# A block's work spread over all five groups of an iteration, and TensorE's sums tied to the ring additions of two groups back

## The chip, the cores and the metric

The kernel runs on one core of one Trainium2 chip. The time is device microseconds of that core for one launch; of several runs the median counts. TensorE is PE in the rows below, VectorE is DVE, ScalarE is ACT, GpSimd is POOL, and SyncE is SP.

## The reference

The layer normalises each node's row, gates it with a ReLU, sends it along typed edges, averages per node and type, and adds a residual. There are 6,250 nodes of 128 features, 106,250 edges sorted by target, among them one edge from each node to itself, and 8 types.

```python
def _L0_gnn_ref(x, W, W_root, bias, edge_index, edge_type):
    x_j = x[src]
    out = x @ W_root + bias
    for r in range(num_rels):
        m = (edge_type == r).astype(x.dtype)
        msg = x_j @ W[r] * m[:, None]
        agg = jax.ops.segment_sum(msg, dst, num_segments=n)
        cnt = jax.ops.segment_sum(m, dst, num_segments=n)
        out = out + agg / jnp.maximum(cnt, 1.0)[:, None]
    return out
h = jnp.maximum(_layernorm(x, axis=-1), 0.0)
x = x + _L0_gnn_ref(h, L0_gnn_W, L0_gnn_W_root, L0_gnn_bias, edge_index, edge_type_8)
```

## The kernel before

The kernel first normalises all rows and stores them as a table `h_table` in HBM. Then GpSimd fetches source rows: one indirect DMA (L501) brings the 128 rows that one tile of edges needs into a slot of `hg`. There are 801 tiles, three to a group, five groups to an iteration, 54 iterations. The slots hold ten groups, so GpSimd waits before a group for TensorE's sums of the group ten back (`group_summed`).

For each tile VectorE writes a one-hot matrix `onehot` of (type, node) against a window of nodes (L1016; 104, 160 or 184 columns). TensorE multiplies the fetched rows by it, sums the tiles of a group in one of five PSUM banks `acc` (L1488), counts the edges (L1492) and adds a flag of 1024 per self edge (L1495). VectorE adds the finished bank of two groups back to `ring`, an SBUF ring of sums and counts for the nodes in work (`add_group`, L1030). Its 580 columns hold five blocks of 116 nodes; every fifth block the overhang of the ring is folded back (L1040).

A block `b` is taken up two iterations after its own. Its steps are: TensorE transposes the block's own rows into PSUM, `ownT` (`own_transpose`, L1504). VectorE makes `blk`, in two halves of four types each: one operation (L1065) masks the own rows by the flag into `own_part`, a second (L1071) adds the ring's sums. ScalarE copies `ownT` to `hT` (L624). TensorE transposes the counts (L1511), ScalarE copies them and clears the ring's columns (L633, L642), and VectorE makes the inverse counts (L1076, L1081, L1088). TensorE multiplies `blk` by the eight weights (`relations`, L1522) into two banks `fin`, and `hT` by the root weight (`root_of`, L1529, L1530). VectorE adds the root product (L1103, term 0) and eight scaled products (L1113, terms 1 to 8) to `x_all`, and SyncE stores the rows. The semaphores `z_low`, `z_high` and `z_root` say that types 0 to 3, types 4 to 7 and the root product are ready, and `blk_made` counts the halves of `blk`.

Every engine's order is written out by hand in its `iteration`, group by group (`q` from 0 to 4). Before, the own transpose stands in group 2, both halves of `blk` and the counts in group 3, types 0 to 2 in group 4, type 3 and the root product in group 0 of the next iteration and types 4 to 7 in its group 1. VectorE's inverse counts stand in the next iteration's group 1 and the terms in its groups 2 to 4, three to a group. The last four blocks are done in a tail of their own (`end`).

`own_part` is one PSUM area, used by both halves in turn, so the second half waits until the first is added:

```python
own_part = fin[:, 0, 0:R // 2 * BLK].rearrange("p (r n) -> p r n", r=R // 2)
```

## Time and profile before

| what | value |
|---|---|
| median of 3 runs | 1033.27 us (1031.82 to 1034.36) |
| time of the profiled execution | 1032.6 us |
| its span in the profile | 1030.9 us |
| busy: TensorE | 770.9 us, 75% |
| busy: VectorE | 710.8 us, 69% |
| busy: GpSimd | 768.6 us, 75% |
| mean granted clock of TensorE | 0.801 of full speed |

The span runs from the first instruction to the end of the last; 1.7 us of the execution lie around it. A row of a timeline begins with start and length in microseconds. What stands in square brackets at its end is the idle time of that engine before the row and what ended it; "issue" is time in which the engine waited for nothing that the profile shows.

### The profile page before, as it was taken

Reading aid. Unit: us, or ns where it says so; the run is one execution under the profiler, and the core shown is the slowest. Engines: PE = TensorE matmul, PEld = TensorE weight load, DVE = VectorE, ACT = ScalarE, POOL = GpSimd, SP = SyncE. Lnnn points to the kernel's source line nnn. Section 1 sums busy time; section 2 is a strip of 40 time slices with the busy share of each in tenths; the row PEclk is TensorE's granted clock in tenths of the full one; section 3 lists DMA queues with packets and bytes.
Section 4 is the critical chain, followed back from the end, with each engine's and each line's share of the span. In section 5 each row is a group of like instructions: output and inputs, shape, how many; then the busy total and the mean of one; then the engine's idle time right before and its main releaser. Section 6 shows DMA issues by size and latency. Waiting matters only on the chain.

```text
span 1030.9 us, 15406 instructions
## 1 busy us (share of the span) xinstructions
PE 770.9 (75%) x4350; PEld 604.3 (59%) x4350; DVE 710.8 (69%) x2296; ACT 423.7 (41%) x877; POOL 768.6 (75%) x820
## 2 busy tenths in 40 slices
PE   0476778768777777787787787787777878878787
PEld 0365666656566665565565565565655656656666
DVE  7797988778777665665666656656656666666575
ACT  8882434234334243243343342442433423424323
POOL 7777777777777777777777777777777777777772
PEclk9996887786879878878768778678787687786779
DMA  9693222212222222222222222222222222222221
GB/s 286 182 223 81 60 54 56 55 54 56 56 58 57 56 56 56 55 57 56 54 59 54 57 56 54 59 54 57 56 57 54 59 55 57 56 56 56 57 56 34
DMA packets 51609, 71.44 MB, mean 69 GB/s; under 512 B 13843, under 2 KB 36662, under 8 KB 51526
## 3 DMA queue, kind: packets, MB, share of 16 engines
q0 software_dynamic: 25632, 52.55, 19.5%
q1 hardware_dynamic: 25894, 17.90, 6.7%
q8 instruction: 38, 0.62, 0.3%
q14 instruction: 45, 0.37, 0.1%
HBM read 63.99 MB, written 6.40 MB: 68 GB/s over the span
## 4 chain that ended last, share of the span: by engine, by line
POOL 60%; issue 20%; DVE 8%; PE 4%; DMA 2%; SPq 2%; DVEq 0%; ACT 0%; POOLq 0%; ACTq 0%
POOL hg L501 60%; PE acc L1488 2%; SPq L418 2%; DVE onehot L1016 2%; DVE ring L1030 1%; DMA hg<-h_table,src_i 1%; DVE x_all L1113 1%; PE fin L1615 1%; DVE fin L1065 1%; DMA x_all<-in_x 1%; DVE blk L1071 1%; PE zp L1625 0%; PE acc L1492 0%; DVE blk L1275 0%; DVE blk L1272 0%
## 5 line engine op out<-in xcount | busy, mean ns | idle before, releaser
L501 POOL DMA_INDIRECT hg<-h_table,src_i x777 | 743.1, 956 | 237.7 <-issue 232.5
L1488 PE MATMUL acc<-onehot,hg 128*128 128x104 f32 (+2 forms) x1602 | 475.3, 399 | 205.4 <-DMA hg<-h_table,src_i 172.1
L1488 PEld LDWEIGHTS acc<-onehot,hg 128*128 128x128 f32 x1602 | 309.6, 241 | 317.7 <-issue 203.8
L1016 DVE TENSOR_SCALAR onehot<-iota,key_f 128x104 f32<-128x104 f32 (+2 forms) x801 | 230.1, 306 | 10.9 <-issue 2.3
L1492 PE MATMUL acc<-onehot,ones_bf 128*128 128x104 bf16 (+2 forms) x801 | 218.9, 273 | 0.0
L1030 DVE TENSOR_TENSOR ring<-ring,acc 128x512 f32 x267 | 180.7, 677 | 50.1 <-PE acc L1495 49.7
L624 ACT ACTIVATE hT<-zp 128x116 f32<-128x116 f32 x50 | 13.4, 267 | 451.6 <-DVE fin L1065 451.6
L1113 DVE SCALAR_TENSOR_TENSOR x_all<-fin,inv,x_all 116x128 f32<-116x128 f32 x400 | 137.0, 343 | 23.9 <-PE fin L1522 23.2
L1522 PE MATMUL fin<-w_sb,blk 128*116 128x128 f32 x800 | 145.4, 328 | 0.0
L614 ACT ACTIVATE loop_far<-iota,loop_key 96x256 f32<-96x256 f32 x267 | 134.1, 502 | 14.7 <-ACT loophot L617 0.7
L617 ACT ACTIVATE loophot<-loop_far,ones 96x256 bf16<-96x256 f32 x267 | 135.6, 508 | 8.7
L1522 PEld LDWEIGHTS fin<-w_sb,blk 128*116 128x116 f32 x800 | 132.3, 233 | 0.7
L1065 DVE SCALAR_TENSOR_TENSOR fin<-ring,zp 128x464 f32<-128x464 f32 x100 | 64.5, 645 | 86.3 <-PE zp L1504 84.6
L1492 PEld LDWEIGHTS acc<-onehot,ones_bf 128*128 128x128 bf16 x801 | 101.9, 127 | 0.0
L642 ACT ACTIVATE ring<-zeros 128x928 f32<-128x928 f32 x100 | 91.9, 966 | 0.0
L1103 DVE TENSOR_TENSOR x_all<-zp,x_all 116x128 f32<-116x128 f32 x50 | 14.5, 290 | 109.2 <-PE zp L1530 102.6
L1495 PE MATMUL acc<-loophot,flags_bf 96*128 96x256 bf16 x267 | 87.8, 329 | 0.9 <-ACT loophot L617 0.9
L1071 DVE TENSOR_TENSOR blk<-ring,fin 128x464 f32<-128x464 f32 x100 | 63.7, 637 | 10.3
L1511 PEld LDWEIGHTS zp<-ident,ring 1*116 1x116 f32 x400 | 41.4, 198 | 28.0 <-issue 28.0
L1511 PE MATMUL zp<-ident,ring 1*116 1x1 f32 x400 | 45.4, 230 | 11.3 <-ACT hT L624 11.3
L1495 PEld LDWEIGHTS acc<-loophot,flags_bf 96*128 96x128 bf16 x267 | 31.6, 118 | 26.9 <-issue 13.4
L633 ACT ACTIVATE cnt<-zp 116x8 f32<-116x8 f32 x50 | 8.8, 175 | 76.1 <-PE zp L1511 76.0
(147 smaller groups left out, 370.7 us busy)
## 6 DMA issues: line engine op xcount, KB each, us to landing
hg<-h_table,src_i POOLq DMA_INDIRECT x777, 2.5
out<-x_all SPq DMA_DIRECT2D x53, 58.0 KB
x_all<-in_x SPq DMA_DIRECT2D x7, 384.0 KB, 7.2
h_table<-h_all SPq DMA_DIRECT2D x7, 384.0 KB
h_all<-h_table SPq DMA_DIRECT2D x5, 504.0 KB
x_all<-in_x SPq DMA_DIRECT2D x5, 504.0 KB
w_sb<-in_L_gnn_W SPq DMA_DIRECT2D x1, 512.0 KB
h_all<-h_table SPq DMA_DIRECT2D x1, 448.0 KB
```

The costliest lines, as they stand in the source:

```text
L501: nc.gpsimd.indirect_dma_start(out=hg[:, slot_of(t), :], out_offset=None, in_=x if g < XG else table, in_offset=bass.IndirectOffsetOnAxis( ...
L614: nc.scalar.activation(loop_far[:, :], iota[0:GT * SLOTS, :], ACT.Abs, bias=loop_key[:, bass.ds(g, 1)], scale=-1.0).then_inc(loop_far_read ...
L617: nc.scalar.activation(loophot[:, q, :], loop_far[:, :], ACT.Relu, bias=ones[0:GT * SLOTS, 0:1], scale=-1.0).then_inc(loophot_ready, 1)
L642: nc.scalar.activation(ring[:, a, :, slot], zeros[:, :].rearrange("p (r n) -> p r n", r=R), ACT.Copy).then_inc(slot_clear, 1)
L1016: nc.vector.tensor_scalar(onehot[:, t, 0:(e - a) * R].rearrange("p (r n) -> p r n", r=R), by_node[:, :, a:e], key_f[:, bass.ds(i * IT + t, ...
L1030: nc.vector.tensor_tensor(ring[:, :, :, at], ring[:, :, :, at], acc[:, q, :, :].rearrange("p a (r n) -> p a r n", r=R), ALU.add).then_inc( ...
L1113: nc.vector.scalar_tensor_tensor(out=x_b, in0=fin[0:BLK, r // (R // 2), at:at + F], scalar=inv[:, r:r + 1], in1=x_b, op0=ALU.mult, op1=ALU ...
L1488: nc.tensor.matmul(both[:, 0, :, a:e], hg[:, slot, :], hot.rearrange("p (r n) -> p r n", r=R), start=(j == 0), stop=(j == n - 1), skip_gro ...
L1492: nc.tensor.matmul(both[:, 1, :, a:e], ones_bf[:, :], halves, start=False, stop=False, skip_group_check=True)
L1495: nc.tensor.matmul(acc[:, q, 1, :], flags_bf[:, :], loophot[:, q, :], start=False, stop=True, skip_group_check=True).then_inc(group_summed, 1)
L1511: last = nc.tensor.transpose(cntT[:, r:r + 1], ring[0:1, 1, r, at:at + BLK], ident[0:1, 0:1])
L1522: last = nc.tensor.matmul(fin[0:BLK, r // (R // 2), at:at + F], blk[:, r, :], w_sb[:, r, :], start=True, stop=True)
```

## The change

`own_part` becomes two areas, one in each bank of `fin`, and VectorE's mask reads the own rows from `hT` in SBUF, which ScalarE copies first, and no longer from `ownT` in PSUM. The steps of a block are put into other groups: the own transpose and its copy into group 0, the counts into group 2, the first half of `blk` into VectorE's group 2 and the second into group 3, the root product and types 0 and 1 into TensorE's group 3, types 2 and 3 into group 4, types 4 and 5 into the next iteration's group 0 and types 6 and 7 into its group 1. VectorE makes the inverse counts and term 0 in group 4 of the block's own iteration, and terms 1 to 8 two by two in groups 0 to 3 of the next. ScalarE clears the ring's columns in group 3. TensorE's wait at the head of a group's sums changes from the addition of five groups back to that of two groups back, and it holds from the third group of the program on; the tail begins with the steps that are left over.

```diff
...
         zp = pb("zp", [P, 512])
-        own_part = fin[:, 0, 0:R // 2 * BLK].rearrange("p (r n) -> p r n", r=R // 2)
+        own_part = [fin[:, half, 0:R // 2 * BLK].rearrange("p (r n) -> p r n", r=R // 2) for half in range(2)]
         cntT = zp[0:BLK, P:P + R]
...
                     act.wait_ge(z_root, b)
-                act.wait_ge(own_part_made, 2 * b + 2)
+                    act.wait_ge(own_part_made, 2 * b)
+                act.wait_ge(own_T, b + 1)
                 nc.scalar.activation(hT[:, :], ownT, ACT.Copy).then_inc(own_sb, 1)
...
                     if b is not None:
+                        if q == 0:
+                            own_to_sbuf(b)
+                        if q == 2:
+                            counts_to_sbuf(b)
                         if q == 3:
-                            own_to_sbuf(b)
-                        if q == 4:
-                            counts_to_sbuf(b)
                             clear(b, slot, 1)
...
-            def make_block(b):
+            def make_half(b, half):
                 slot = bass.ds((b % RING) * BLK, BLK)
-                dve.wait_ge(own_T, b + 1)
-                for half, z_done in ((0, z_low), (1, z_high)):
-                    rs = slice(half * (R // 2), (half + 1) * (R // 2))
-                    if half == 0 and not static(b):
+                rs = slice(half * (R // 2), (half + 1) * (R // 2))
+                if half == 0:
+                    dve.wait_ge(own_sb, b + 1)
+                    if not static(b):
                         dve.wait_ge(term_added, terms_before(b - 1) + R // 2 + 1)
-                    if half == 1:
-                        dve.wait_ge(blk_made, 2 * b + 1)
-                    nc.vector.scalar_tensor_tensor(out=own_part, in0=ring[:, 1, rs, slot], scalar=LOOP_FLAG / 2,
-                                                   in1=ownT.unsqueeze(1).to_broadcast([P, R // 2, BLK]),
-                                                   op0=ALU.is_ge, op1=ALU.mult).then_inc(own_part_made, 1)
-                    if not static(b):
-                        dve.wait_ge(z_done, b)
-                    dve.wait_ge(own_part_made, 2 * b + half + 1)
-                    nc.vector.tensor_tensor(blk[:, rs, :], ring[:, 0, rs, slot], own_part, ALU.add).then_inc(blk_made, 1)
+                elif not static(b):
+                    dve.wait_ge(y_ready, b)
+                nc.vector.scalar_tensor_tensor(out=own_part[half], in0=ring[:, 1, rs, slot], scalar=LOOP_FLAG / 2,
+                                               in1=hT[:, :].unsqueeze(1).to_broadcast([P, R // 2, BLK]),
+                                               op0=ALU.is_ge, op1=ALU.mult).then_inc(own_part_made, 1)
+                if not static(b):
+                    dve.wait_ge((z_low, z_high)[half], b)
+                dve.wait_ge(own_part_made, 2 * b + half + 1)
+                nc.vector.tensor_tensor(blk[:, rs, :], ring[:, 0, rs, slot], own_part[half], ALU.add).then_inc(blk_made, 1)
...
                     between = []
-                    if done is not None:
-                        if q == 1:
-                            between = inverse_counts(done)
-                        if q >= 2:
-                            between = add_terms(done, range((q - 2) * 3, (q - 1) * 3))
+                    if done is not None and q < 4:
+                        between = add_terms(done, range(2 * q + 1, 2 * q + 3))
+                    if b is not None and q == 4:
+                        between = inverse_counts(b) + add_terms(b, range(0, 1))
                     if tiles_in(i, q):
...
                         finish_sums(b, min(i * GROUPS, GALL) if isinstance(i, int) else i * GROUPS)
-                    if q == 3 and b is not None:
-                        make_block(b)
+                    if q in (2, 3) and b is not None:
+                        make_half(b, q - 2)
                     if part_at(i, q, 0, 0) is not None:
...
                 at, at_last = places_of(ENDI), places_of(ITERS - 1, 0, GALL + 2 - (ITERS - 1) * GROUPS)
-                onehots(ENDI, 0, GT, inverse_counts(b0 - 1))
+                onehots(ENDI, 0, GT, add_terms(b0 - 1, range(1, 3)))
                 add_group(EARLY - 2, 3, at[0])
-                onehots(ENDI, 1, GT, add_terms(b0 - 1, range(0, 3)))
+                onehots(ENDI, 1, GT, add_terms(b0 - 1, range(3, 5)))
                 add_group(EARLY - 1, 4, at[1])
...
                 finish_sums(b1, EARLY)
-                in_turn(add_terms(b0 - 1, range(3, ADDS)))
+                in_turn(add_terms(b0 - 1, range(5, ADDS)))
                 make_last_block(b0)
...
                 g = i * GROUPS + q
-                if not static(i):
-                    pe.wait_ge(group_added, g - GROUPS + 1)
+                if not isinstance(g, int) or g >= 2:
+                    pe.wait_ge(group_added, g - 1)
                 both = acc[:, q, :, :].rearrange("p a (r n) -> p a r n", r=R)
...
-                if r0 == 0 and done is None:
+                if r0 == 0:
+                    pe.wait_ge(blk_made, 2 * b + 1)
+                if r0 == R // 2:
                     pe.wait_ge(blk_made, 2 * b + 2)
-                if not static(b) and r0 == R // 2:
-                    pe.wait_ge(y_ready, b)
                 for r in range(r0, r1):
...
                     if q == 0 and done is not None:
-                        relations(done, R // 2 - 1, R // 2, z_low)
-                        root_of(done)
+                        relations(done, R // 2, R - 2, None)
                     if q == 1 and done is not None:
-                        relations(done, R // 2, R, z_high)
+                        relations(done, R - 2, R, z_high)
                     if b is not None:
+                        if q == 0:
+                            own_transpose(b)
                         if q == 2:
-                            own_transpose(b)
+                            count_transposes(b)
                         if q == 3:
-                            count_transposes(b)
+                            root_of(b)
+                            relations(b, 0, 2, None)
                         if q == 4:
-                            relations(b, 0, R // 2 - 1, None)
+                            relations(b, 2, R // 2, z_low)
                     if static(i, STATICS - 2) and q == 1:
...
                 b0, b1, b2, b3 = TAILB
-                relations(b0 - 1, R // 2 - 1, R // 2, z_low)
-                root_of(b0 - 1)
                 relations(b0 - 1, R // 2, R, z_high)
...
```

VectorE, the end of group 3 of an iteration in the middle of the program (L1016 is the one-hot, L1030 the addition to the ring, L1065 the mask, L1071 the sum into `blk`), before:

```order
L1016 TENSOR_SCALAR onehot<-iota,key_f 128x184
L1113 SCALAR_TENSOR_TENSOR x_all<-fin,inv,x_all 116x128 [waits term_added,z_high]
L1030 ISA [waits group_summed,group_added]
L1030 TENSOR_TENSOR ring<-ring,acc 128x16x32
L1065 SCALAR_TENSOR_TENSOR fin<-ring,zp 128x464 [waits term_added,own_T]
L1071 TENSOR_TENSOR blk<-ring,fin 128x464 [waits own_part_made,z_low]
L1065 SCALAR_TENSOR_TENSOR fin<-ring,zp 128x464 [waits blk_made]
L1071 TENSOR_TENSOR blk<-ring,fin 128x464 [waits own_part_made,z_high]
```

The same engine in the changed kernel, the whole of group 2 of such an iteration (line numbers are 2 higher; group 3 is alike, with terms 7 and 8 and the other half):

```order
L1018 TENSOR_SCALAR onehot<-iota,key_f 128x104 [waits group_added]
L1115 SCALAR_TENSOR_TENSOR x_all<-fin,inv,x_all 116x128 [waits term_added,z_high]
L1018 TENSOR_SCALAR onehot<-iota,key_f 128x160
L1115 SCALAR_TENSOR_TENSOR x_all<-fin,inv,x_all 116x128 [waits term_added]
L1018 TENSOR_SCALAR onehot<-iota,key_f 128x184
L1032 ISA [waits group_summed,group_added,slot_clear]
L1032 TENSOR_TENSOR ring<-ring,acc 128x16x32
L1067 SCALAR_TENSOR_TENSOR fin<-ring,hT 128x464 [waits term_added,own_sb]
L1073 TENSOR_TENSOR blk<-ring,fin 128x464 [waits own_part_made,z_low]
```

One half stands in each of two groups now, and the mask takes its second operand from `hT` where it took it from `zp`, the PSUM bank that holds `ownT`.

TensorE, the sums of the program's third group, before:

```order
L1488 MATMUL acc<-onehot,hg 128x8x13 [waits t_h_ready,onehot_ready]
L1492 MATMUL acc<-onehot,ones_bf 128x8x13
L1488 MATMUL acc<-onehot,hg 128x8x20 [waits t_h_ready,onehot_ready]
L1492 MATMUL acc<-onehot,ones_bf 128x8x20
L1488 MATMUL acc<-onehot,hg 128x8x23 [waits t_h_ready,onehot_ready]
```

The same place in the changed kernel (line numbers are 1 higher):

```order
L1489 MATMUL acc<-onehot,hg 128x8x13 [waits t_h_ready,onehot_ready,group_added]
L1493 MATMUL acc<-onehot,ones_bf 128x8x13
L1489 MATMUL acc<-onehot,hg 128x8x20 [waits t_h_ready,onehot_ready]
L1493 MATMUL acc<-onehot,ones_bf 128x8x20
L1489 MATMUL acc<-onehot,hg 128x8x23 [waits t_h_ready,onehot_ready]
```

The group's first product now waits for the addition of the first group to the ring as well.

## Rows read from the trace of the kernel before

**Rows 1.** The profile's page: span, and busy time by engine.

```profile
span 1030.9 us, 15406 instructions
PE 770.9 (75%) x4350; PEld 604.3 (59%) x4350; DVE 710.8 (69%) x2296; ACT 423.7 (41%) x877; POOL 768.6 (75%) x820
```

**Rows 2.** The page's chain that ended last, shares of the span by engine.

```profile
POOL 60%; issue 20%; DVE 8%; PE 4%; DMA 2%; SPq 2%; DVEq 0%; ACT 0%; POOLq 0%; ACTq 0%
```

**Rows 3.** The page's groups: line, engine, operation, count | busy, mean ns | idle before.

```profile
L501 POOL DMA_INDIRECT hg<-h_table,src_i x777 | 743.1, 956 | 237.7 <-issue 232.5
L1065 DVE SCALAR_TENSOR_TENSOR fin<-ring,zp 128x464 f32<-128x464 f32 x100 | 64.5, 645 | 86.3 <-PE zp L1504 84.6
```

**Rows 4.** The view of line L501: durations min/median/max, its waits, its landing.

```profile
L501 POOL DMA_INDIRECT hg<-h_table,src_i x777: 940/944/1683, 34.0 to 1013.5; - x195
...
PE acc L1495: 5.1, 14
...
DMA to landing us min/median/max: 2.4/2.5/8.6
```

**Rows 5.** Timeline of VectorE's masks and GpSimd's fetches around 511 us.

```profile
511.11 0.65 DVE L1065 SCALAR_TENSOR_TENSOR fin<-ring,zp 128x464 f32<-128x464 f32 x1 [2.13 <-PE zp L1504]
511.29 0.94 POOL L501 DMA_INDIRECT hg<-h_table,src_i  x1 [0.30 <-issue]
...
512.54 0.94 POOL L501 DMA_INDIRECT hg<-h_table,src_i  x1 [0.30 <-issue]
```

**Rows 6.** Timeline: three fetches that began under another VectorE operation.

```profile
198.42 0.42 DVE L862 SCALAR_TENSOR_TENSOR fill<-rank,words 126x256 f32<-126x256 f32 x1
198.47 1.19 POOL L501 DMA_INDIRECT hg<-h_table,src_i  x1 [0.30 <-issue]
...
498.55 0.15 DVE L1081 SCALAR_TENSOR_TENSOR cnt<-cnt,unflag 116x8 f32<-116x8 f32 x1
498.68 1.07 POOL L501 DMA_INDIRECT hg<-h_table,src_i  x1 [0.30 <-issue]
...
519.90 0.69 DVE L1040 TENSOR_TENSOR ring<-ring 128x512 f32<-128x512 f32 x1
520.02 1.39 POOL L501 DMA_INDIRECT hg<-h_table,src_i  x1 [0.30 <-issue]
```

**Rows 7.** Timeline of the start: fetches, the third group's sums, the first ring addition.

```profile
46.02 0.76 PE L1488 MATMUL acc<-onehot,hg 128*128 128x104 f32 x2
46.27 0.95 POOL L501 DMA_INDIRECT hg<-h_table,src_i  x1 [1.17 <-PE acc L1495]
47.54 0.69 DVE L1030 TENSOR_TENSOR ring<-ring,acc 128x512 f32 x1
48.30 0.42 PE L1495 MATMUL acc<-loophot,flags_bf 96*128 96x256 bf16 x1
50.02 0.95 POOL L501 DMA_INDIRECT hg<-h_table,src_i  x1 [0.30 <-issue]
```

**Rows 8.** Timeline of the tail: VectorE's terms, the last fetch, the last group's sums.

```profile
996.27 2.35 DVE L1113 SCALAR_TENSOR_TENSOR x_all<-fin,inv,x_all 116x128 f32<-116x128 f32 x6 [0.26 <-DVE ring L1040]
998.54 0.63 DVE L1272 SCALAR_TENSOR_TENSOR blk<-ring,tail_hT 128x464 f32<-128x464 f32 x1
1013.51 0.94 POOL L501 DMA_INDIRECT hg<-h_table,src_i  x1 [0.30 <-issue]
1019.39 0.37 PE L1488 MATMUL acc<-onehot,hg 128*128 128x104 f32 x2
```

**Rows 9.** Timeline of TensorE: relations at the lower and the higher clock, count transposes.

```profile
506.96 1.04 PE L1522 MATMUL fin<-w_sb,blk 128*116 128x128 f32 x8
...
987.34 0.95 PE L1511 MATMUL zp<-ident,ring 1*116 1x1 f32 x8
991.07 1.71 PE L1522 MATMUL fin<-w_sb,blk 128*116 128x128 f32 x8
```

**Rows 10.** Windows: us, busy PE, PEld, DVE, ACT, POOL (instructions), PEclk, DMA, GB/s.

```profile
40.00:1010.00 970.00, 751.78 (x4209) 588.40 (x4208) 669.23 (x2083) 382.82 (x781) 734.79 (x769) 0.79 0.25 63
```

## The prediction

> **What bounds the kernel now.** I read the page's busy times first [rows 1]: no engine is busy for more than 75% of the span, so busy time alone names no bound. The chain that ended last does [rows 2]: 60% of it is work on GpSimd and another 20% is "issue". In the group of line L501 [rows 3] a fetch lasts 0.956 us on average, and the idle time in front of 777 of them is 237.7 us, nearly all of it "issue": 0.30 us per fetch in which GpSimd waits for nobody. The timeline shows the pace, a fetch at 511.29 and the next at 512.54 [rows 5]: 1.25 us, so the fifteen of an iteration take 18.7 us, and all 801 about 1000 us of a span of 1030.9. GpSimd waits for TensorE 14 times, 5.1 us in all [rows 4]; 14 x 0.30 of that are the usual 0.30, so only 0.9 us are real waiting, and they fall in one place, before the fetch at 46.27 [rows 7].
>
> So there are three places where the time can change: the start, where a fetch waits for TensorE; the length of a fetch itself; and the tail, after the last fetch. What happens in between on TensorE, VectorE and ScalarE costs nothing as long as the ten groups of slots are not used up.
>
> The length of a fetch is not constant. The shortest and the median are 0.940 and 0.944 us, the longest is 1.683 and the mean is 0.956 [rows 3, 4]: (0.956 - 0.944) x 777 = 9.3 us of lengthening. The timeline shows with what it goes together [rows 6]. The fetch at 520.02 began 0.12 us after VectorE had begun L1040, whose two inputs both lie in SBUF; that operation had 0.57 us to go, and the fetch took 1.39, 0.45 too long. The fetch at 198.47 began under L862, two SBUF inputs as well: 0.37 us to go, 0.25 too long. Both come to the same: **a fetch that begins under such an operation is longer by what is left of it, less about 0.13 us.** Against them stands the mask of today, L1065, with one input in SBUF and one in PSUM: the fetch at 511.29 began 0.18 us into it and took 0.94 [rows 5].
>
> **The change part by part.** *The mask's second operand.* The 100 masks of the 50 blocks outside the tail [rows 3] now read `hT`, so they have two SBUF inputs of the kind in rows 6, and each lasts 0.645 us. If one is met by the beginning of a fetch in its first 0.645 - 0.13 = 0.515 us, the fetch grows by 0.26 us on average. Fetches begin every 1.25 us, so at an arbitrary place 0.515 / 1.25 = 41% are met: 100 x 0.41 x 0.26 = 10.6 us, all of it on GpSimd's chain. The bounds are 0 (no mask is met) and 100 x 0.515 = 51 us (each is met at its start). The masks will not fall evenly: VectorE follows TensorE, TensorE follows the landing of fetches, and an iteration is exactly fifteen fetches, so a mask stands at about the same place against the fetches in block after block, apart from the changes of TensorE's clock. If one half is always met and the other never, it is 50 x 0.26 = 13 us, close to the even figure. I take 10.6.
>
> The Trainium skill, "SBUF — State Buffer", section "SBUF: two separate sides", says that VectorE with two SBUF inputs and GpSimd hold a shared pair of ports exclusively, and that the later one stands still for the whole instruction of the earlier. By that the 0.13 us would not be hidden, and the sum would be 100 x 0.645² / 2 / 1.25 = 16.6 us (an estimate); the fetches of rows 6 bear out the lock and its side, but lost 0.12 us less each.
>
> *VectorE's other steps.* Terms, one-hots and the small inverse-count operations move to other groups. One of these, L1081, has two SBUF inputs too; with the one-hot behind it, it made the fetch at 498.68 last 1.07, 0.13 too long [rows 6]. It now stands in group 4. How much of today's 9.3 us goes and what comes anew can't be read; the bounds are -9.3 and about +5, and I take -2, since today's place of these operations is one that is met.
>
> *TensorE's wait, in the loop.* Behind it on TensorE are the products of that group; who waits for these is GpSimd, ten groups later, and VectorE's addition. Added to this, VectorE now waits after the first one-hot of group 0 and of group 2 for types just multiplied, and with it the addition that TensorE waits for. Each such turn leaves TensorE idle for two terms (2 x 0.39, six took 2.35 [rows 8]), two one-hots (an estimate, 0.25 each) and an addition (0.69 [rows 7]), about 2 us. In a period of 18.7 us there is room at either clock level for a while, and the slots are the cover. I cost it at nothing; the second rival says what it costs without that cover.
>
> *TensorE's wait, at the start.* The third group's sums began at 46.02 and the first addition ended at 47.54 + 0.69 = 48.23 [rows 7]. They can now begin at about 48.3, 2.3 us later. They lasted until 48.30 + 0.42 = 48.72, so 2.7 us at the lower level (1.2 GHz); now they end at about 51.0. The fetch that takes their slots went at 50.02; GpSimd's fetch at 46.27 went 0.25 us after the sums that it waited for (TensorE's next product begins at 46.02). So this one goes at 51.3: **+1.3 us**, from 0 if they are much faster to +1.6. Later groups are behind by the same 2.3 us or less, while their fetches are another 3.75 us apart, so this happens once.
>
> *The tail.* VectorE has six terms left there between the addition and the first half of the tail's `blk`, 2.35 us [rows 8]; now four: -0.8. The terms ahead of them now wait for the types multiplied at the end of TensorE's group 4, which gives back some 0.2. So **-0.6 us**. The bounds: +0.5, and -3.4, since the last fetch goes at 1013.51 and lands 2.5 us later [rows 4, 8], at 1016.0, while its group's sums began only at 1019.39.
>
> *The rest* (two areas instead of one, the copies and clears of ScalarE in earlier groups, the dropped wait of the second half) shortens waits of engines that have slack, and is worth nothing while GpSimd sets the pace. The clears now stand in front of ScalarE's last flag matrix of the iteration; that is needed a group later.
>
> **The sum.** 1032.6 of the profiled execution + 10.6 - 2 + 1.3 - 0.6 = 1041.9. The median of the runs before, 1033.27, is 0.7 above that execution, so I expect a median of **1042 us**.
>
> **The rivals.** *The masks miss the fetches* (not slower). Mechanism: both masks of a block stand at a fixed place after a landing; fetches begin 1.25 us apart, and 59% of the places are free. Place: groups 2 and 3 of every iteration. If both halves stand free at both clock levels, the masks add 0. Then 1033.3 + 1.3 - 0.6 - 2 = 1032, within 0.3%; if today's lengthenings go as well and the tail gains its 3.4, it is 1033.3 + 1.3 - 9.3 - 3.4 = 1022 at the best, and around 1028 in the middle. For it: the place is fixed, so all may miss together. Against it: with two halves and two levels of the clock, four places would all have to be free. Faster from the point where the masks cost under 1.3 us less than what the small operations and the tail give.
>
> *TensorE becomes the bound* (slower still). At the lower level an iteration's products take 5 x 2.7 + 1.7 for eight relations + 0.95 for the counts [rows 7, 9] and about 1 for the root and the transpose, 17.2 us; with two turns of 2 us and one of 1 (term 0 and an addition) 22.2. At the higher level, 2.4 GHz, eight relations take 1.04 instead of 1.71 [rows 9], so 10.5 + 5 = 15.5. Against 18.7 it decides from a lower-level share of 3.2 / 6.7 = 48%. Today the mean granted clock is 0.79 [rows 10], so the lower level holds 42%. At 60% an iteration would take 19.5, and 50 of them 40 us more: 1075. Against it: where TensorE falls behind it no longer waits for landings, and is busier.
>
> *The change does nothing*: the new wait is always met already, and the mask's operand doesn't matter to GpSimd, because L862 and L1040 lengthen fetches for another reason than their two SBUF inputs. Then 1033 + 1.3 = 1034.
>
> The page "GPSIMD Engine Reference", section "8. Key points", of the Trainium skill names two SBUF inputs as a reason of contention with VectorE, which speaks against this last rival.
>
> **How the numbers follow.** A run of this kernel can be told from no change from about 0.3%, 3.1 us. Masks lengthen the fetches by 4 to 25 us: 0.70, all slower. Masks miss: 0.20, of it 0.10 faster and 0.10 within 0.3%. TensorE bound: 0.04. Nothing: 0.06, within 0.3%. So slower 0.74, same 0.16, faster 0.10. The range goes from 1031, which leaves out the better half of the first rival, to 1058, where both halves are met in every block at their middle (1033.3 + 26 - 2 + 0.7); about 0.1 lies below it and 0.07 above.
>
> **What would show it.** The group of L501 would have a mean of about 0.968 us, and the fetches that are too long would begin under the mask's line in the timeline; if instead the mean stays at 0.956, the masks miss. The start: a real wait of GpSimd for TensorE near 51 us. The tail: its first half of `blk` about 15 us before the last fetch, as before, or earlier. Idle time of GpSimd for TensorE in the middle of the program would mean the second rival, and the prediction would be wrong by its step on TensorE's wait.

## The result and the profile after

The changed kernel takes 1126.07 us (median of 10 runs, 1120.24 to 1131.5) against 1033.81 us for the kernel before on the same chip (1031.82 to 1035.24). The ratio is 1.0891, 95% interval 1.0864 to 1.0918: 92 us slower, where 1042 us and a range up to 1058 had been forecast.

The profile's page of the changed kernel, span and busy times, the chain that ended last, and three groups with their idle time; these answer to [rows 1 to 3]:

```profile
span 1120.9 us, 15406 instructions
PE 838.6 (75%) x4350; PEld 697.3 (62%) x4350; DVE 712.5 (64%) x2296; ACT 421.9 (38%) x877; POOL 771.9 (69%) x820
...
PE 61%; DVE 29%; issue 3%; SPq 1%; DVEq 1%; DMA 0%; ACT 0%
...
L501 POOL DMA_INDIRECT hg<-h_table,src_i x777 | 746.4, 961 | 294.7 <-issue 204.2
L1489 PE MATMUL acc<-onehot,hg 128*128 128x104 f32 (+2 forms) x1602 | 493.3, 433 | 240.7 <-DVE ring L1032 228.0
...
L1067 DVE SCALAR_TENSOR_TENSOR fin<-ring,hT 128x464 f32<-128x464 f32 x100 | 64.2, 642 | 0.0
```

GpSimd's work is the same (771.9 us, before 768.6), but the chain no longer runs through it at all. It runs through TensorE (61%) and VectorE (29%). The list of waits says on what: engine, line and tile, for whom, total us, times, longest us.

```profile
DVE x_all L1115 <- PE fin L1523: 268.8, 99, 3.5
...
PE acc L1489 <- DVE ring L1032: 228.0, 145, 14.0
...
POOL hg L501 <- PE acc L1496: 86.3, 105, 1.9
```

VectorE's terms wait for TensorE's relations (99 times, that is twice a block), TensorE's sums wait for VectorE's addition, and GpSimd waits for TensorE 105 times where it was 14 [rows 4]. One such turn in the timeline of the changed kernel (start, us):

```profile
506.50 1.06 PE L1523 MATMUL fin<-w_sb,blk 128*116 128x128 f32 x4
506.98 0.95 POOL L501 DMA_INDIRECT hg<-h_table,src_i  x1 [0.74 <-PE acc L1496]
507.60 0.35 DVE L1115 SCALAR_TENSOR_TENSOR x_all<-fin,inv,x_all 116x128 f32<-116x128 f32 x1 [3.42 <-PE fin L1523]
...
508.08 0.34 DVE L1115 SCALAR_TENSOR_TENSOR x_all<-fin,inv,x_all 116x128 f32<-116x128 f32 x1
...
508.57 0.68 DVE L1032 TENSOR_TENSOR ring<-ring,acc 128x512 f32 x1
...
509.30 0.47 PE L1489 MATMUL acc<-onehot,hg 128*128 128x104 f32 x2 [1.73 <-DVE ring L1032]
...
516.45 0.47 PE L1489 MATMUL acc<-onehot,hg 128*128 128x104 f32 x2 [1.84 <-DVE ring L1032]
...
519.49 0.76 PE L1489 MATMUL acc<-onehot,hg 128*128 128x104 f32 x2 [0.60 <-DVE ring L1032]
```

TensorE finishes types 2 and 3 of a block at 507.56. VectorE has stood still for 3.42 us for them, with the addition queued behind. It does two terms, two one-hots and the addition, and only then may TensorE go on, at 509.30. Each waits for the other in turn, here in group 0; the same happens in group 2 (1.84 us at 516.45). A third, shorter wait stands in group 3 (0.60 us at 519.49), where the first half's mask and sum, one-hots and two terms that need not wait stand ahead of the addition. Counted over 48 iterations in the middle of the program (groups 20 to 259), TensorE waits for the ring 44 times in group 0 (1.78 us on average), 47 times in group 2 (1.76), 39 times in group 3 (0.96), 5 times in group 1 (0.81) and never in group 4.

TensorE's granted clock around these waits, in windows of the same stretch (columns: from:to, us, busy of PE, PEld, DVE, ACT, POOL with instructions, PEclk, DMA share, GB/s):

```profile
502.00:507.50 5.50, 5.50 (x22) 4.30 (x21) 1.11 (x3) 1.58 (x4) 3.85 (x5) 0.50 0.22 54
507.50:509.30 1.80, 0.07 (x2) 0.00 (x1) 1.70 (x6) 0.00 (x0) 1.38 (x2) 1.00 0.12 36
509.30:511.30 2.00, 2.00 (x15) 1.90 (x16) 1.85 (x7) 0.00 (x0) 1.20 (x2) 0.90 0.19 55
511.30:514.60 3.30, 3.30 (x16) 2.81 (x14) 0.22 (x1) 2.18 (x5) 2.57 (x3) 0.55 0.20 53
514.60:516.40 1.80, 0.01 (x1) 0.00 (x0) 1.75 (x6) 0.00 (x0) 1.31 (x2) 1.00 0.13 36
516.40:518.40 2.00, 1.95 (x15) 1.58 (x16) 1.90 (x6) 0.00 (x0) 1.53 (x2) 0.83 0.24 66
518.40:523.00 4.60, 4.00 (x19) 3.37 (x19) 3.14 (x11) 3.87 (x8) 3.44 (x4) 0.50 0.25 68
```

The higher level (1.00) stands where TensorE does nothing, 0.07 and 0.01 us of work in 1.8 us. Soon after the work has begun again the lower level follows (0.55 and 0.50), and most of the work is done at that. Over the middle of the program the granted clock is 0.68, where it was 0.78. The windows from 105 to 1010 us, before and after, and TensorE's largest wait before (its counterpart after stands above, 228.0 us in 145 waits):

```profile
105.00:1010.00 905.00, 702.72 (x3912) 549.12 (x3913) 614.14 (x1889) 341.92 (x690) 686.20 (x719) 0.78 0.21 56
105.00:1010.00 905.00, 706.92 (x3582) 587.87 (x3580) 569.97 (x1751) 312.13 (x629) 645.81 (x672) 0.68 0.20 52
...
PE acc L1488 <- DMA hg<-h_table,src_i: 172.1, 287, 2.0
```

TensorE's idle share is the same, 202 and 198 us of 905, or 22%. What differs is how the idle time lies: over the whole program in 287 waits for landings of 0.60 us on average before, and in 145 waits for the ring of 1.57 us after (one of 14.0 us outside this window among them).

Iteration by iteration (from one term 0, L1105, to the next) the length follows the clock:

```profile
255.92:278.92 23.00, 18.14 (x92) 14.98 (x92) 13.81 (x41) 7.12 (x15) 14.55 (x16) 0.57 0.18 46
...
404.03:422.65 18.62, 14.12 (x80) 11.74 (x80) 11.84 (x36) 7.02 (x15) 12.98 (x15) 0.77 0.18 49
422.65:443.10 20.45, 15.64 (x80) 13.11 (x80) 11.80 (x37) 7.05 (x15) 14.94 (x16) 0.67 0.21 55
```

A straight line through all 49 iterations gives 16.1 us where all of it ran at the higher level and 22.7 at the lower (a clock of 0.67 is a lower-level share of 66%). The shares run from 0.34 to 0.86 and the correlation is 0.72, so both ends of the line are estimates. The mean share is 63.5% and the mean iteration 20.3 us, against GpSimd's 18.7: 15.8 us of work and 4.5 us of idle time. Before, by the window above, it was 14.5 us of work and 4.2 of idle time in 18.7.

**Where the 90 us of the span come from.** Summed over all 801 fetches of a trace, GpSimd's account has three changeable items: idle time ahead of a fetch above the usual 0.30 us, length of a fetch above 0.944 us, and the tail after the last fetch's end. From before to after the idle time goes from 0.9 to 58.3 us, the lengthening from 10.5 to 13.4, the tail from 16.4 to 46.1: 57.4 + 2.9 + 29.7 = 90.0, the whole difference of the spans (1120.9 - 1030.9). The tail is the same cause: the slots let the fetches run ahead of TensorE, whose arrears are worked off after the last one.

### The profile page after: what moved, and what is told of

The parts are those of the page before. It is cut to its first block, busy times and chain, and to the rows that moved or that the text cites. A ratio compares the mean times of both kernels' runs of the same rounds, so it can differ in the third digit from the quotient of the medians.

```text
span 1120.9 us, 15406 instructions
## 1 busy us (share of the span) xinstructions
PE 838.6 (75%) x4350; PEld 697.3 (62%) x4350; DVE 712.5 (64%) x2296; ACT 421.9 (38%) x877; POOL 771.9 (69%) x820
## 4 chain that ended last, share of the span: by engine, by line
PE 61%; DVE 29%; issue 3%; SPq 1%; DVEq 1%; DMA 0%; ACT 0%
PE acc L1489 31%; PE fin L1523 13%; DVE ring L1032 8%; DVE x_all L1115 7%; DVE onehot L1018 6%; PE acc L1493 6%; PE acc L1496 3%; PE zp L1531 3%; DVE blk L1073 2%; DVE fin L1067 2%; PE zp L1530 2%; SPq L418 1%; PE fin L1618 1%; PE zp L1505 1%; DMA x_all<-in_x 0%
## 5 line engine op out<-in xcount | busy, mean ns | idle before, releaser
L501 POOL DMA_INDIRECT hg<-h_table,src_i x777 | 746.4, 961 | 294.7 <-issue 204.2
L1489 PE MATMUL acc<-onehot,hg 128*128 128x104 f32 (+2 forms) x1602 | 493.3, 433 | 240.7 <-DVE ring L1032 228.0
L1489 PEld LDWEIGHTS acc<-onehot,hg 128*128 128x128 f32 x1602 | 345.4, 267 | 306.4 <-DVE ring L1032 262.1
L1018 DVE TENSOR_SCALAR onehot<-iota,key_f 128x104 f32<-128x104 f32 (+2 forms) x801 | 244.6, 311 | 11.4 <-issue 3.1
L1493 PE MATMUL acc<-onehot,ones_bf 128*128 128x104 bf16 (+2 forms) x801 | 237.1, 296 | 0.0
L1523 PE MATMUL fin<-w_sb,blk 128*116 128x128 f32 x800 | 185.8, 376 | 0.0
L625 ACT ACTIVATE hT<-zp 128x116 f32<-128x116 f32 x50 | 13.4, 268 | 423.9 <-PE zp L1505 423.9
L1523 PEld LDWEIGHTS fin<-w_sb,blk 128*116 128x116 f32 x800 | 157.6, 267 | 13.0 <-issue 11.9
L1493 PEld LDWEIGHTS acc<-onehot,ones_bf 128*128 128x128 bf16 x801 | 110.7, 138 | 0.0
L1496 PE MATMUL acc<-loophot,flags_bf 96*128 96x256 bf16 x267 | 96.9, 363 | 0.0
L1105 DVE TENSOR_TENSOR x_all<-zp,x_all 116x128 f32<-116x128 f32 x50 | 14.6, 292 | 90.7 <-PE zp L1531 76.9
L1067 DVE SCALAR_TENSOR_TENSOR fin<-ring,hT 128x464 f32<-128x464 f32 x100 | 64.2, 642 | 0.0
L1512 PEld LDWEIGHTS zp<-ident,ring 1*116 1x116 f32 x400 | 34.7, 169 | 13.2 <-issue 13.2
```

Of the source, the lines that this page charges most:

```text
L501: nc.gpsimd.indirect_dma_start(out=hg[:, slot_of(t), :], out_offset=None, in_=x if g < XG else table, in_offset=bass.IndirectOffsetOnAxis( ...
L1018: nc.vector.tensor_scalar(onehot[:, t, 0:(e - a) * R].rearrange("p (r n) -> p r n", r=R), by_node[:, :, a:e], key_f[:, bass.ds(i * IT + t, ...
L1067: nc.vector.scalar_tensor_tensor(out=own_part[half], in0=ring[:, 1, rs, slot], scalar=LOOP_FLAG / 2, in1=hT[:, :].unsqueeze(1).to_broadcas ...
L1489: nc.tensor.matmul(both[:, 0, :, a:e], hg[:, slot, :], hot.rearrange("p (r n) -> p r n", r=R), start=(j == 0), stop=(j == n - 1), skip_gro ...
L1493: nc.tensor.matmul(both[:, 1, :, a:e], ones_bf[:, :], halves, start=False, stop=False, skip_group_check=True)
L1496: nc.tensor.matmul(acc[:, q, 1, :], flags_bf[:, :], loophot[:, q, :], start=False, stop=True, skip_group_check=True).then_inc(group_summed, 1)
```

## The experiments

All twelve in one table; the items are those of GpSimd's account in the profiled execution, "ring" is TensorE's idle time for the addition (PE's row of the waits), "clock" the granted clock from 105 to 1010 us. The ratio is to the kernel before on the same chip.

| kernel | us | ratio (95%) | ring | clock | idle | longer | tail |
|---|---|---|---|---|---|---|---|
| before | 1033.8 | | 0 | 0.78 | 0.9 | 10.5 | 16.4 |
| after | 1126.1 | 1.0891 (1.0864 to 1.0918) | 228 | 0.68 | 58.3 | 13.4 | 46.1 |
| old_wait | 1035.3 | 1.0031 (1.0020 to 1.0043) | 0 | 0.75 | 0.6 | 13.7 | 16.1 |
| wait_only | 1034.4 | 1.0024 (1.0015 to 1.0034) | 43 | 0.77 | 1.8 | 11.2 | 16.1 |
| add_first | 1038.7 | 1.0057 (1.0040 to 1.0073) | 103 | 0.74 | 2.8 | 17.1 | 14.6 |
| first0 | 1044.0 | 1.0088 (1.0065 to 1.0111) | 176 | 0.71 | 7.4 | 16.8 | 15.1 |
| first2 | 1040.8 | 1.0080 (1.0058 to 1.0101) | 196 | 0.75 | 4.0 | 14.5 | 14.9 |
| three_back | 1037.4 | 1.0028 (1.0014 to 1.0042) | 0 | 0.77 | 1.8 | 14.2 | 16.6 |
| filler | 1039.7 | 1.0061 (1.0040 to 1.0083) | 76 | 0.93 | 0.5 | 16.5 | 15.7 |
| filler_4 | 1046.2 | 1.0133 (1.0119 to 1.0147) | 155 | 0.81 | 13.0 | 12.1 | 15.6 |
| filler_before | 1030.5 | 0.9980 (0.9965 to 0.9995) | 0 | 0.87 | 1.6 | 7.2 | 16.5 |
| mask_sbuf | 1031.6 | 0.9988 (0.9979 to 0.9998) | 0 | 0.77 | 0.6 | 7.8 | 16.2 |
| mask_early | 1032.2 | 0.9987 (0.9975 to 0.9999) | 0 | 0.75 | 0.0 | 8.6 | 17.2 |
| mask_early_fill | 1029.7 | 0.9968 (0.9956 to 0.9981) | 0 | 0.92 | 2.0 | 9.6 | 14.1 |

A 0 under "ring" means that the list of PE's waits has no such row. The first two runs ask which part of the change is slow, the next four where the circle closes, the fillers what the clock has to do with it, and the masks what the prediction's largest term is worth.

### The two halves of the change, one at a time

*old_wait*, the changed kernel with the old wait:

```diff
-                if not isinstance(g, int) or g >= 2:
-                    pe.wait_ge(group_added, g - 1)
+                if not static(i):
+                    pe.wait_ge(group_added, g - GROUPS + 1)
```

> The changed kernel with one thing undone: TensorE's wait at the head of a group's sums is again for the addition of five groups back. Theory (the wait of two groups back closes a circle between TensorE and VectorE, and the circle sets the pace): GpSimd sets the pace again, TensorE's idle time for the ring addition goes from 228 us to under 15, the granted clock rises from 0.71 to about 0.80, and the time is 1034 plus 5 to 15 us for lengthened fetches, 1036 to 1050. Rival (the spread of the block's steps is slow by itself, since VectorE's terms now stand behind products just multiplied): the 269 us of VectorE's waiting for the relations stay and the time stays above 1100. If about half of the 92 us goes, both have a part.

1035.25 us, ratio 1.0031, just under the expected 1036. VectorE still waits for the relations, and TensorE no longer for the ring. The row below is of old_wait:

```profile
DVE x_all L1115 <- PE fin L1523: 188.7, 93, 3.3
```

So 188.7 us of waiting on VectorE cost next to nothing where TensorE is tied to additions of five groups back. The spread alone is only 0.31% slow. The clock rose only to 0.773 over the whole program, not to the 0.80 expected.

*wait_only*, the kernel before with only the new wait:

```diff
-                if not static(i):
-                    pe.wait_ge(group_added, g - GROUPS + 1)
+                if not isinstance(g, int) or g >= 2:
+                    pe.wait_ge(group_added, g - 1)
```

> The kernel before with one thing added: TensorE's wait for the addition of two groups back. Theory: the wait needs the spread to close a circle. Before, the terms follow their relations by a group or more, so the additions come early and only the two masks and sums of group 3 (2 x (0.645 + about 0.6) us) stand between products and an addition; TensorE then waits under 1 us per iteration and the time is 1030 to 1045. Rival (the wait alone is what costs): TensorE's idle time for the ring is over 150 us and the time above 1100.

1034.39 us, ratio 1.0024. TensorE waits 42.6 us for the ring, 0.85 an iteration, and GpSimd keeps the pace. **Alone, the spread costs 0.31% and the wait 0.24%; together they cost 8.9%.** This run also shows the prediction's start term by itself, in the timeline of wait_only:

```profile
50.27 0.42 PE L1495 MATMUL acc<-loophot,flags_bf 96*128 96x256 bf16 x1
...
50.96 0.94 POOL L501 DMA_INDIRECT hg<-h_table,src_i  x1 [1.55 <-PE acc L1495]
```

### Where the circle closes

*add_first*, the changed kernel, its wait kept, with VectorE's addition ahead of the terms in groups 0, 2 and 4 (three one-hots, addition, terms):

```diff
+                    first = done is not None and q in (0, 2, 4)
                     if tiles_in(i, q):
-                        onehots(i, q, tiles_in(i, q), between)
+                        onehots(i, q, tiles_in(i, q), [] if first else between)
+                    if first:
+                        add_group(g - 2, (q - 2) % GROUPS, at[q], 2 * (done + 1) if q == 2 else None)
```

> The changed kernel with the wait of two groups back kept, but VectorE's order within groups 0, 2 and 4 changed: three one-hots, then the addition to the ring, then the terms (and the inverse counts) that wait for TensorE's new products. Theory (the circle runs through the terms that stand ahead of the addition): the circle is cut, TensorE's idle time for the ring falls from 228 us to under 40, and the time to 1036 to 1060. Rival (the addition itself is late for another reason, or the lower clock keeps TensorE behind once it is behind): within 2% of 1126.

1038.67 us. 86 of the 92 us (by the ratios) go with an order of three operations, with the same wait and the same spread. The idle time for the ring fell to 103 us, not under 40 as expected, so part of the tie remains, in groups 1 and 3 (31 and 45 us in the 48 iterations counted above); but it is short enough for GpSimd to set the pace (2.8 us of idle time).

*first0* and *first2*, the same with `q == 0` or `q == 2` in place of `q in (0, 2, 4)`:

> The changed kernel with the addition put ahead of the terms in group 0 alone; groups 2 and 4 stay as changed, so of the three places where the circle closes one is cut. By the fit of the changed kernel's 49 iterations (22.7 us where the whole iteration runs at the lower clock level, 16.1 at the higher) less one turn of about 2 us, an iteration takes 20.7 or 14.1 and falls behind GpSimd's 18.7 only from a lower-level share of 70%. Theory (what decides is whether TensorE's own iteration is longer than GpSimd's): one cut is enough, 1035 to 1050. Rival (each turn costs its own 2 us on the path whatever the others do): about half of the gain, 1070 to 1095.

> The changed kernel with the addition put ahead of the terms in group 2 alone, the counterpart of the run with group 0 alone, which took 1044. Theory (any one turn of about 2 us less brings TensorE's iteration to about GpSimd's 18.7): 1035 to 1055. Rival (the circle closes in group 0, where TensorE has just done two types and the next types stand behind; group 2's turn is hidden): above 1080.

1043.95 and 1040.83 us: either cut alone is enough for most of it. In first0 the waits of group 0 are gone and those of group 2 stay (47 of 1.74 us). In first2 three waits of group 2 are left, those of group 0 stay (44 of 1.75 us), and those of group 3 grow from 37 to 85 us, since the two terms now stand between the addition and the mask of group 2. So the idle time for the ring is still 176 and 196 us of 228. The turns don't add up one by one, and their sum doesn't tell the time; what matters is whether TensorE's iteration is longer than GpSimd's.

*three_back*, the changed kernel with the wait for three groups back:

```diff
-                if not isinstance(g, int) or g >= 2:
-                    pe.wait_ge(group_added, g - 1)
+                if not isinstance(g, int) or g >= 3:
+                    pe.wait_ge(group_added, g - 2)
```

> The changed kernel with TensorE's wait for the addition of three groups back, where it is of two. Theory: the addition that stands behind terms just multiplied is then wanted a whole group later (2.7 us of sums at the lower level and the relations), which covers the turn of 2 us, so TensorE's idle time for the ring falls from 228 us to under 20 and the time to 1034 to 1045. Rival (the terms' waits for relations are what holds VectorE, with any tie between the two engines): above 1080.

1037.37 us, and no idle time of PE for the ring in the list. VectorE's waits for the relations are 194.0 us, near to old_wait's 188.7. One group of slack opens the circle.

### The clock

*filler*, the changed kernel with unused products where TensorE would wait:

```diff
                 g = i * GROUPS + q
+                if q in (0, 2) and not static(i):
+                    for k in range(10):
+                        nc.tensor.matmul(acc[:, q, 0, 0:P], ident[:, :], ident[:, :], start=True, stop=True)
                 if not isinstance(g, int) or g >= 2:
```

> The changed kernel with ten products of 128 x 128 added, whose results nobody uses, into the bank that is written next, at the head of TensorE's groups 0 and 2, ahead of the wait of two groups back: TensorE works through most of the 2 us in which it would wait (ten take 1.3 us at the higher level and 2.1 at the lower, by the eight relations of rows 9). Theory (the waits cost twice: their own time, and the clock, which falls because TensorE stands still in them): the granted clock rises from 0.71 to 0.80 or more and the iteration, by the fit 22.7 us low and 16.1 high, comes near 18.7: 1035 to 1065. Rival (the clock doesn't depend on these waits): the granted clock stays at 0.71 or below, nothing is won, 1120 to 1160.

1039.65 us: 86 of the 92 us (by the ratios) go by **adding** work to TensorE, with every wait and every order of the changed kernel left as they were. In the timeline of filler, one such place:

```profile
505.82 2.45 PE L1477 MATMUL acc<-ident 128*128 128x128 f32 x20
508.11 0.37 PE L1492 MATMUL acc<-onehot,hg 128*128 128x104 f32 x2
```

And the window of filler from 105 to 1010 us (columns as above):

```profile
105.00:1010.00 905.00, 786.03 (x5902) 696.36 (x5902) 617.49 (x1919) 345.36 (x696) 687.60 (x714) 0.93 0.22 56
```

The clock is 0.93 (0.68 in the changed kernel), and at that level even with 2 x 2.45 us of filler an iteration fits into GpSimd's 18.7. The ten products are recorded as 20 and took 2.45 us, not the 1.3 expected; the reason is a misreading that stands below.

*filler_4*, four products in place of ten:

> The changed kernel with four unused products instead of ten at each of the two places (0.5 us at the higher level, 0.85 at the lower). Theory (what counts is the share of the lower clock level, by the fit 16.1 + 6.6 x share us an iteration against 18.7): the granted clock comes to lie between 0.71 and 0.92; at 0.80 (share 40%) the time is about 1040, at 0.76 (share 48%) the iteration takes 19.3 and the time is about 1070. Rival (the place or the length of the filler matters, not the clock): the time stays at 1126 with a higher clock, or falls to 1040 with an unchanged one.

1046.23 us at 0.81. A lower-level share of 38% should give 18.6 us an iteration by the fit, and so about 1040; it is 6 us more, 13.0 us of real idle time on GpSimd. The direction and most of the size hold; where the 6 us come from was not looked for.

*filler_before*, the ten products in the kernel before, behind its own wait:

> The kernel before with the same ten unused products of 128 x 128 at the heads of TensorE's groups 0 and 2, a control for the run on the changed kernel. Theory (a higher clock helps only where TensorE's own iteration is longer than GpSimd's 18.7 us): the granted clock rises from 0.80 to 0.88 or more as it did there, and the time stays within 0.5% of 1034, since GpSimd sets the pace; the tail may gain up to 1 us. Rival (a higher clock speeds the program in itself): 1020 or below.

1030.51 us. The clock rose from 0.78 to 0.87 and the tail did not change (16.5); the 2.5 us (medians 1032.97 and 1030.51) go with shorter fetches (7.2 us of lengthening instead of 10.5, against 0.7 us more idle time). A higher clock is worth next to nothing where GpSimd sets the pace, and 86 us where TensorE does.

### The masks

*mask_sbuf*, the kernel before with the mask's second operand from `hT`, which ScalarE copies ahead of it, in its group 2 (ScalarE's own waits for that are left out here):

```diff
-                        if q == 3:
+                        if q == 2:
                             own_to_sbuf(b)
...
-                dve.wait_ge(own_T, b + 1)
+                dve.wait_ge(own_sb, b + 1)
...
-                                                   in1=ownT.unsqueeze(1).to_broadcast([P, R // 2, BLK]),
+                                                   in1=hT[:, :].unsqueeze(1).to_broadcast([P, R // 2, BLK]),
```

> The kernel before with the mask's second operand alone changed: ScalarE copies the block's own rows to SBUF early in group 3 and VectorE's mask reads them there, so both its inputs lie in SBUF. Theory of the prediction (a fetch that begins under such an operation is longer by what is left of it less 0.13 us): in the trace of before 86 of the 100 masks are met by a fetch's beginning, which at unchanged places would be 30 us; with masks that fall evenly it is 10.6. So 1043 to 1064, and the lengthened fetches all begin under the mask's line. Rival (the operand's place doesn't matter to GpSimd): 1034, within 0.3%.

1031.6 us, a miss: the masks did not keep their places. The timeline of mask_sbuf, where [rows 5] show the same iteration before:

```profile
511.09 0.94 POOL L501 DMA_INDIRECT hg<-h_table,src_i  x1 [0.30 <-issue]
...
511.15 0.65 DVE L1066 SCALAR_TENSOR_TENSOR fin<-ring,hT 128x464 f32<-128x464 f32 x1 [2.36 <-ACT hT L625]
...
512.34 0.94 POOL L501 DMA_INDIRECT hg<-h_table,src_i  x1 [0.30 <-issue]
```

The fetch now begins 0.06 us ahead of the mask and the next one after its end, and neither is longer. In the whole program 12 of 100 masks were met, where 86 had been; those 12 lengthened their fetches by 1.86 us, by the rule of the prediction 1.91.

*mask_early*, old_wait with the second mask and its sum moved ahead of group 3's addition:

```diff
+                    if q == 3 and b is not None:
+                        make_half(b, 1)
                     if not isinstance(g, int) or g >= 2:
                         add_group(...)
...
-                    if q in (2, 3) and b is not None:
-                        make_half(b, q - 2)
+                    if q == 2 and b is not None:
+                        make_half(b, 0)
```

> The changed kernel with the wait of five groups back, and VectorE's second mask and its sum into blk put ahead of group 3's addition to the ring. With the old wait and without this move, 48 of the 50 second masks began 0.24 to 0.8 us ahead of a fetch, most of them 0.25 to 0.37, and the lengthened fetches under masks summed to 9.5 us, nearly all in the second half. The addition takes 0.59 us from its start to the mask's, so the second masks then begin about 0.85 to 0.95 us ahead of the next fetch and, being 0.645 long, end before it; the fetch before had begun already. By the prediction's rule (only a fetch that begins under the mask is longer) the 8.5 us go: 1025 to 1029, ahead of both kernels. Rival (the fetch is hurt by any overlap, or the masks slide back to the same place): 1033 to 1037.

1032.17 us. In old_wait 56 masks were met and lengthened fetches by 9.5 us (rule: 9.8), like this one:

```profile
608.27 0.64 DVE L1067 SCALAR_TENSOR_TENSOR fin<-ring,hT 128x464 f32<-128x464 f32 x1
...
608.62 1.11 POOL L501 DMA_INDIRECT hg<-h_table,src_i  x1 [0.30 <-issue]
```

In mask_early 21 were met, for 2.1 us. So 7.4 of the 8.5 us went as meant, but other operations that moved along lengthened fetches by 2.3 us more (6.5 instead of 4.2), and the tail grew by 1.1: the time fell by some 4 us (spans 1033.5 and 1029.5), not by 8, and missed the expected 1025 to 1029.

*mask_early_fill*, mask_early with the ten products at the heads of groups 0 and 2:

> The best version so far (the changed kernel, the wait of five groups back, the second mask ahead of group 3's addition) with the ten unused products at the heads of TensorE's groups 0 and 2. With GpSimd setting the pace a higher clock can give only the tail: its 17.2 us after the last fetch hold TensorE's last sums and products. So 0 to 2 us less, 1030 to 1032.5, if the masks keep their places against the fetches; since VectorE follows TensorE, they may move, which is worth from -8 us (none met) to +25 (half of them met in the middle).

1029.7 us, ratio 0.9968 (0.9956 to 0.9981), ahead of both kernels by more than the measurement's uncertainty. The tail is shorter by 3.1 us than in mask_early, more than the 2 expected, at a clock of 0.92; 1.0 us more of lengthening and 2.0 us of idle time take most of that back.

## Why the prediction was wrong

**The step that failed is TensorE's wait in the loop, costed at nothing.** The mechanism was named (a turn of "about 2 us", twice, and one of 1), and the two measured 1.78 and 1.76 us on average. The third does not stand where the prediction put it, at term 0 in group 4, but in group 3, with 0.96 us. The wait itself came to 228 us of TensorE's idle time, and what failed is the reason for costing it at nothing, the room in the period and the cover of the slots.

- *TensorE's own iteration was too short in the sum, by a misread count.* "Eight relations take 1.04 instead of 1.71 [rows 9]" took eight records for eight types. A product of 32-bit data leaves two records here (a transpose leaves one): the changed kernel's page has 800 under L1523 for 50 blocks of eight types (the row stands below), and ten filler products came as 20. So [rows 9] show four types, and eight take 2.08 and 3.42. With that the prediction's own sums become 15.5 + 1.04 = 16.5 us at the higher level and 22.2 + 1.71 = 23.9 at the lower (the fit: 16.1 and 22.7), and TensorE falls behind from a share of (18.7 - 16.5) / (23.9 - 16.5) = 30%, not 48%. The other terms were not exact either: at the measured share of 63.5% the sum so mended gives 16.2 us of work and 5 of turns, where 15.8 and 4.5 us were measured. By the fit TensorE falls behind from (18.7 - 16.1) / 6.6 = 39%. So the 42% that the prediction read from [rows 10] lay below its limit and slightly above the measured one; at 42% an iteration takes 18.9 us by the fit, some 10 us more in all.

```profile
L1523 PE MATMUL fin<-w_sb,blk 128*116 128x128 f32 x800 | 185.8, 376 | 0.0
```

- *The clock was held fixed.* The argument "where TensorE falls behind it no longer waits for landings, and is busier" was wrong: the waits for landings were replaced by waits for the ring, the idle share stayed at 22%, and the granted clock fell from 0.78 to 0.68 in the loop. Of the 1.6 us by which an iteration is longer, 1.3 are the same work at a lower clock (15.8 us instead of 14.5) and 0.3 are idle time. By the fit, the step from a share of 42% to 63.5% is 6.6 x 0.215 = 1.4 us an iteration, some 70 of the 90 us (an estimate). The fillers show that this part is the clock's: with the circle closed and more work, the time is 1039.7. Why the clock fell is shown only so far: work in the place of two of the waits raises it. The sum of the waits alone does not set it, since first2 waits 196 us for the ring at a clock of 0.75. In the windows of the changed kernel above the level swings from 1.00 in the wait to 0.50 to 0.55 in the work after it. The Trainium skill, page "TensorE: Matmul & The Clock Gate", section "A second HAM failure mode: psum-queue depth-cycling", describes a kernel in which short idle times between groups of products, while these cycle through PSUM banks, made the clock swing between its two levels. The swing in these windows agrees.
- *The slots as cover.* They cover a delay, not a longer period. At 20.3 us against 18.7 they are used up early, and GpSimd's real waits, apart from the start, begin at 159 us.
- *The rival was the right one* ("TensorE becomes the bound", 1075 at a share of 60%), with a chance of 0.04. At the measured 63.5% its own formula gives 15.5 + 6.7 x 0.635 = 19.8; 20.3 was measured. That it comes so near is in part luck: its work is too short by 1.0 us (14.8 for 15.8) and its turns too long by 0.5. The range left this rival out. What the prediction named as its sign is there: GpSimd waits for TensorE in the middle of the program, 105 times.

The other terms can be read where GpSimd keeps the pace, in old_wait and wait_only:

- *The masks*, +10.6: 9.5 in old_wait (56 met; 41 expected), 7.8 in the changed kernel. That the even figure lies near is in part luck: the masks did not fall evenly, 13 of the first halves and 43 of the second were met, nearer to the prediction's case of one half always met. The rule (the rest of the operation less 0.13 us) gives 9.8 and 8.0. The rival that all masks miss holds for other placings: 12 met in mask_sbuf. The Trainium skill's rule ("SBUF — State Buffer", section "SBUF: two separate sides"), that the later one stands still for the whole of the earlier one's instruction, would give the sum of all rests in old_wait, 17.0 us; the trace shows 0.13 us less for each fetch. That a mask with one input in PSUM costs nothing is borne out: 86 met in the kernel before, with 0.0 us of lengthening in sum.
- *VectorE's other steps*, -2: 13.7 - 9.5 = 4.2 us are left in old_wait where it was 10.5, so -6.3, inside the bounds given.
- *The start*, +1.3: 1.55 - 0.30 = 1.25 us at 50.96 in wait_only. In the changed kernel itself no fetch near 51 us waits, since GpSimd came to it 0.7 us later already (50.69 where it was 50.02).
- *The tail*, -0.6: -0.3 in old_wait and in wait_only, +0.2 in three_back. In the changed kernel it is hidden in TensorE's arrears.
- The sum of these four in old_wait is +3.2 - 0.3 - 0.3, and its span is 2.6 us longer than before. So the 1042 was too high for the terms that the prediction did cost, and the wait that decided was not among them.

## What to carry to other kernels

Before a wait is costed at nothing, add up the waiting engine's whole period with the wait in it, at both levels of the clock, and compare it with the period of the engine that sets the pace; slots cover a delay, not a longer period. Two changes that are nearly free one at a time (a tighter tie between two engines, and operations that wait for fresh results ahead of the one that is waited for) can close a circle together: follow a wait to what is queued ahead of the operation that ends it, and put that operation first. Before a row's count is read as a number of operations, compare the group's total with what the program issues: here one product left two records.

## What the runs showed of the hardware that was not expected

- TensorE's granted clock fell from 0.78 to 0.68 with its idle share the same (22%), where the idle time lay in fewer and longer waits (145 of 1.57 us instead of 287 of 0.60). Unused products in two of these places raised it: 0.81 with four and 0.93 with ten products at each place. The kernel with ten is 7.7% faster than the one with none (1039.7 and 1126.1 us).
- Which operations meet a fetch is set by fractions of a microsecond. Waiting for one copy of 0.27 us moved the masks of mask_sbuf so that 12 of 100 were met instead of 86.
